# V of a quantised attention block: projected from its exact codes in place of split weights, and transposed by DMA

## The chip, the cores and the metric

One core of a Trainium2 chip runs the whole kernel in one launch. The metric is the device time of one execution in microseconds. Engines are named as in the profile: PE (TensorE matmuls), PEld (its weight loads), DVE (VectorE), ACT (ScalarE), POOL (GpSimd), SP (SyncE, which issues the DMAs).

## The reference, cut to what matters

```python
x = hidden_states                          # (4, 256, 512)
xn = layernorm(x)
q = xn @ dequant(q_codes, q_scales)        # 32 heads of 128
k = xn @ dequant(k_codes, k_scales)        # 8 heads of 128
v = xn @ dequant(v_codes, v_scales)        # 8 heads of 128
...
out = softmax(rope(q) @ rope(k).T * scale + causal_mask) @ v
s = out @ dequant(o_codes, o_scales)
g = silu(gelu(xn @ inter_w + inter_b) @ output_w + output_b)
return x + s * g
```

`dequant` is `(codes - 8) * scales`, where the codes are integers from 0 to 15 and there is one scale for each 128 input rows and each output column. The hidden size is 512, so every output column has four scales.

## The kernel before, in words

There are 1024 tokens (four sequences of 256) and eight groups g, one for each head of K and V with its four Q heads. fp32 products are made on PE from fp16 halves (hi and lo): hi x hi, hi x lo and lo x hi, written by `product` (lines 2410 to 2412). The normalised input is held transposed as `xnT_hi` and `xnT_lo`, with the hidden size on the partitions in four blocks.

Q and K are projected from exact codes. A code minus 8 is exact in fp16, so `project` (L2429, L2430) needs only two matmuls of 512 columns for each block k of 128 hidden rows: the codes are the stationary operand, xnT_hi and xnT_lo move. The four blocks cannot be summed in PSUM, as each has its own scales. So the four fills of a tile (one head, 512 tokens, transposed: head dimension on the partitions) go to the two banks `ps_proj` in turn; ACT copies fill 0 with its scale into `part` (`first_partial`, L980), and DVE adds fills 1 to 3 with theirs (`add_partial`, L1705). Then comes the rope: SP swaps the halves of the partitions by two DMAs (`swap`), POOL multiplies by the cosine, POOL or DVE by the sine (five of ten tiles each, in the list SINES_ON_POOL), POOL adds (L680), ACT takes the fp16 hi half and POOL the lo half (L692).

V goes another way. ACT reads the codes with a factor (`read_v`, L926), POOL multiplies them by the scales, which a DMA of 256 KB spreads over the partitions (`scale_v`, L632), ACT takes the hi half (`split_hi_v`, L934) and POOL the lo half (`split_lo_v`, L639). `project_v` then has tokens as the stationary operand and the weights moving: for each of four blocks of 128 tokens 4 x 3 matmuls of 128 columns, all in one bank. So V comes out with tokens on the partitions, as `attend` wants it. ACT takes the hi half out of the bank (`v_split_hi`, L1001), DVE the lo half (`v_split_lo`, L1720). V0 is the first 512 tokens, V1 the second.

Per group and sequence `scores` fills a bank for each of four heads, DVE masks and takes the maximum, ACT exponentiates, ACT and DVE write the probabilities as fp16 halves, and SP transposes them by DMA (`transpose_prob`, twelve blocks of 128 x 128 at a time). `attend` multiplies V by them, ACT and DVE split the result, `project_o` (L2524 to L2526, two halves of six 512-column matmuls per 128 tokens) adds it through `ps_o`. `ffn1` and `ffn2` of the feed-forward network are spread among this; half of the groups load w1, half w2.

Every engine runs a list of such steps that is written out by hand, one list for each engine, with semaphores between them; an engine waits at the step whose data isn't there. A steady group is one turn of a loop. The banks of `ps_proj` go round in the order of FILLS, and `bank_free` makes a fill wait until the fill two places earlier has been read:

```python
r = RING.index(Slot(name, part)) - 2
...
if name[0] in "KQ" and part == 0:
    pe.wait_ge(first_read, tile(g, name) + 1)
elif name[0] in "KQ":
    pe.wait_ge(added, 3 * tile(g, name) + part)
elif name[0] == "V":
    pe.wait_ge(v_lo_done, 2 * g + int(name[1]) + 1)
```

## Time and profile before

| | |
|---|---|
| Median of 3 runs | 706.63 us (706.52 to 706.89) |
| The profiled execution | 706.49 us |
| Its span, first to last instruction | 704.4 us |
| Mean granted TensorE clock | 0.999 of 2.4 GHz |
| PE busy | 664.1 us (94%), 4512 matmuls |
| DVE busy | 605.2 us (86%) |
| ACT busy | 503.3 us (71%) |
| POOL busy | 469.8 us (67%) |

The profile is of one execution. A busy time counts an engine as busy while at least one of its instructions is drawn; instructions of one engine overlap in their tails, so durations in a group add up to more than the busy time. An idle time has the instruction that ended it as its releaser. Between 67.7 and 651.8 us the kernel goes through seven turns of 83.3 to 83.6 us.

### The profile page before, as it was taken

How to read it: one execution, taken by the hardware profiler on the slowest of the kernel's cores; microseconds unless marked ns; L12 is line 12 of the kernel's file. 1: busy time of each engine (PE TensorE's matmuls, PEld its weight loads, DVE VectorE, ACT ScalarE, POOL GpSimd, SP SyncE). 2: the span in 40 equal slices, each digit the busy share in tenths (PEclk: the TensorE clock that was granted, in tenths of full speed). 3: DMA queues.
4: the chain of work that ended last, by engine and by line, in shares of the span. 5: the costliest groups of instructions: out<-in, count | busy, mean ns of one | idle time of the engine just before them, and what ended most of it. 6: DMA issues, size and time to landing. Idle time of an engine off the chain costs nothing.

```text
span 704.4 us, 14582 instructions
## 1 busy us (share of the span) xinstructions
PE 664.1 (94%) x4512; PEld 385.3 (55%) x4512; DVE 605.2 (86%) x1478; ACT 503.3 (71%) x1308; POOL 469.8 (67%) x372
## 2 busy tenths in 40 slices
PE   3789999999999999999999999999999999999996
PEld 2274657546475555746466464755647555574542
DVE  6879996798998988698998989779899889869997
ACT  4688875759579694777958686685957878387681
POOL 2998678294884957577693966939489483767700
PEclk9999999999999999999999999999999999999999
DMA  8767466436656464556556364563757645235624
GB/s 316 219 172 174 113 164 136 111 84 130 164 148 145 94 145 116 120 129 135 134 143 147 106 133 121 132 152 80 136 124 188 150 91 120 54 60 137 149 46 142
DMA packets 139275, 94.37 MB, mean 134 GB/s; under 512 B 105920, under 2 KB 106176, under 8 KB 139200
## 3 DMA queue, kind: packets, MB, share of 16 engines
q1 hardware_dynamic: 139056, 93.38, 54.9%
q8 instruction: 38, 0.62, 0.4%
q14 instruction: 37, 0.30, 0.1%
q10 hardware_dynamic: 144, 0.07, 0.0%
HBM read 45.18 MB, written 2.10 MB: 67 GB/s over the span
## 4 chain that ended last, share of the span: by engine, by line
PE 39%; DVE 23%; ACT 13%; POOL 10%; issue 10%; DMA 3%; SPq 1%; POOLq 0%; DVEq 0%; ACTq 0%
DVE part L1705 9%; PE ps_proj L2429 4%; PE ps_proj L2430 4%; PE ps_o L2524 4%; PE ps_o L2526 3%; PE ps_o L2525 3%; POOL rot L680 3%; DMA rope_sin<-part 3%; PE ps_o L2473 2%; PE ps_proj L2412 2%; PE ps_proj L2410 2%; PE ps_proj L2411 2%; POOL qT_lo L692 2%; PE ps_o L2475 2%; PE ps_o L2474 2%
## 5 line engine op out<-in xcount | busy, mean ns | idle before, releaser
L1705 DVE SCALAR_TENSOR_TENSOR part<-ps_proj,q_scale,part 128x512 f32<-128x512 f32 x192 | 143.2, 746 | 13.6 <-ACT part L980 4.7
L664 POOL TENSOR_TENSOR rot<-part,const 128x512 f32<-128x512 f32 x80 | 109.6, 1370 | 33.8 <-DVE part L1705 33.8
L680 POOL TENSOR_TENSOR rot<-rot,rope_sin 128x512 f32<-128x512 f32 x80 | 108.0, 1351 | 24.3 <-DVE rope_sin L1713 21.7
L2429 PE MATMUL ps_proj<-xnT_hi,wq_code 128*128 128x512 f16 x256 | 97.6, 381 | 12.1 <-DVE part L1705 10.5
L1752 DVE SCALAR_TENSOR_TENSOR prob<-ps_s,rowinv,prob 128x128 f16<-128x128 f32 (+1 forms) x256 | 93.1, 410 | 13.5 <-ACT prob L1021 13.4
L2524 PE MATMUL ps_o<-wb_hi,aT_hi 128*128 128x512 f16 x256 | 97.2, 380 | 2.8 <-DVE acc L1775 1.6
L2430 PE MATMUL ps_proj<-xnT_lo,wq_code 128*128 128x512 f16 x256 | 97.0, 379 | 0.0
L2526 PE MATMUL ps_o<-wb_hi,aT_lo 128*128 128x512 f16 x256 | 97.0, 379 | 0.0
L2525 PE MATMUL ps_o<-wb_lo,aT_hi 128*128 128x512 f16 x256 | 97.0, 379 | 0.0
L692 POOL TENSOR_TENSOR qT_lo<-rot,qT_hi 128x512 f16<-128x512 f32 x64 | 76.1, 1191 | 15.9 <-ACT qT_hi L994 15.7
L654 POOL TENSOR_TENSOR wb_lo<-b_stage,wb_hi 128x512 f16<-128x512 f32 x32 | 39.9, 1269 | 70.0 <-ACT wb_hi L949 69.5
L1008 ACT ACTIVATE ps_s<-ps_s,negmax 128x128 f32<-128x128 f32 x128 | 44.3, 346 | 46.9 <-DVE negmax L1732 46.0
L980 ACT ACTIVATE part<-ps_proj,q_scale 128x512 f32<-128x512 f32 x64 | 44.1, 689 | 39.2 <-PE ps_proj L2430 36.8
L2410 PE MATMUL ps_proj<-xnT_hi,w_hi 128*128 128x256 f16 x256 | 69.8, 273 | 0.3 <-DVE v_lo L1720 0.3
L2411 PE MATMUL ps_proj<-xnT_lo,w_hi 128*128 128x256 f16 x256 | 69.8, 273 | 0.0
L2412 PE MATMUL ps_proj<-xnT_hi,w_lo 128*128 128x256 f16 x256 | 69.8, 273 | 0.0
L994 ACT ACTIVATE qT_hi<-rot 128x512 f16<-128x512 f32 x64 | 40.5, 633 | 37.7 <-POOL rot L680 37.6
L2411 PE MATMUL ps_s<-kT_lo,qT_hi 128*128 128x128 f16 (+1 forms) x256 | 62.9, 246 | 0.0
L2410 PE MATMUL ps_s<-kT_hi,qT_hi 128*128 128x128 f16 (+1 forms) x256 | 56.6, 247 | 6.5 <-POOL qT_lo L692 6.3
L2412 PE MATMUL ps_s<-kT_hi,qT_lo 128*128 128x128 f16 (+1 forms) x256 | 62.5, 246 | 0.0
L1021 ACT ACTIVATE prob<-ps_s,rowinv 128x256 f16<-128x256 f32 x128 | 62.1, 485 | 0.0
L1713 DVE TENSOR_TENSOR rope_sin<-rope_sin,const 128x512 f32<-128x512 f32 x40 | 48.8, 1220 | 13.2 <-DMA rope_sin<-part 13.1
(113 smaller groups left out, 1889.9 us busy)
## 6 DMA issues: line engine op xcount, KB each, us to landing
code_ring<-codes SPq DMA_DIRECT2D x80, 256.0 KB, 3.2
rope_sin<-part SPq DMA_DIRECT2D x160, 128.0 KB, 2.4
scale_buf<-scales SPq DMA_DIRECT2D x40, 256.0 KB, 4.1
w_stage<-w SPq DMA_DIRECT2D x32, 256.0 KB, 3.1
yacc<-x SPq DMA_DIRECT2D x4, 512.0 KB, 5.3
pT<-prob SPq DMA_TRANSPOSE x64, 3.8
scale_buf<-x SPq DMA_DIRECT2D x1, 1024.0 KB, 6.1
b_stage<-x SPq DMA_DIRECT2D x1, 1024.0 KB, 5.7
```

Source lines behind the costliest of these rows:

```text
L664: nc.gpsimd.tensor_tensor(rot[:, n % SLOTS, :], part[:, n % SLOTS, :], cos_t, ALU.mult).then_inc(cos_done, 1)
L680: nc.gpsimd.tensor_tensor(rot[:, n % SLOTS, :], rot[:, n % SLOTS, :], rope_sin[:, n % SLOTS, :], ALU.add).then_inc(rope_done, 1)
L1705: nc.vector.scalar_tensor_tensor(out=part[:, n % SLOTS, :], in0=ps_proj[k % 2][:, :], scalar=scale, in1=part[:, n % SLOTS, :], op0=ALU.mul ...
L1752: last = nc.vector.scalar_tensor_tensor(out=prob16[:, p, 1, i, c], in0=ps_s[h][:, c], scalar=rowinv[:, h, st:st + 1], in1=prob16[:, p, 0, ...
L2410: nc.tensor.matmul(out, lh, rh, start=start and k == 0, stop=False)
L2411: nc.tensor.matmul(out, lh, rl, start=False, stop=False)
L2412: last = nc.tensor.matmul(out, ll, rh, start=False, stop=stop and k == n - 1)
L2429: nc.tensor.matmul(ps_proj[k % 2][:, :], w, xnT_hi[:, k, tokens], start=True, stop=False)
L2430: nc.tensor.matmul(ps_proj[k % 2][:, :], w, xnT_lo[:, k, tokens], start=False, stop=True).then_inc(fill_done, 1)
L2524: nc.tensor.matmul(ps_o[:, :], aT_hi[:, b % 2, h, q], wb_hi[:, h, :], start=h == 0, stop=False)
L2525: nc.tensor.matmul(ps_o[:, :], aT_hi[:, b % 2, h, q], wb_lo[:, h, :], start=False, stop=False)
L2526: last = nc.tensor.matmul(ps_o[:, :], aT_lo[:, b % 2, h, q], wb_hi[:, h, :], start=False, stop=h == HPG - 1)
```

## The change: what it does

V takes the way of Q and K. ACT reads its codes as they are; `project_v` makes four fills of two 512-column matmuls with the codes stationary, so V comes out transposed; ACT copies fill 0 with its scale into a new buffer `vT` and DVE adds fills 1 to 3 (`v_add_partial`). ACT takes the fp16 hi half in SBUF and POOL the lo half (`v_split_lo`, now on POOL), and one DMA transpose of eight 128 x 128 blocks (`transpose_v`) brings both halves to tokens on the partitions. The scaling and splitting of V's weights goes, with the DMA of its scales for each group; a small table `v_scale` is loaded once. FILLS has four places for each V tile, V0 between Q1 and Q2 and V1 between Q5 and Q6. The lists of all engines are written anew. SINES_ON_POOL stays as it is. SCORE_BANKS and OUTPUT_BANKS are names for the numbers of banks as they were, 4 and 1.

```diff
-SCALED = ["V", "B0", "B1", "B2", "B3"]
+SCALED = ["B0", "B1", "B2", "B3"]
...
-FILLS = ["K0", "Q0", "Q1", "Q2", "Q3", "V0", "V1", "F0", "K1", "Q4", "Q5", "Q6", "Q7", "F1"]
+FILLS = ["K0", "Q0", "Q1", "V0", "Q2", "Q3", "F0", "K1", "Q4", "Q5", "V1", "Q6", "Q7", "F1"]
...
+SCORE_BANKS, OUTPUT_BANKS = 4, 1
...
 RING = [Slot(name, part) for name in FILLS
-        for part in range(4 if name[0] in "KQ" else 2 if name[0] == "F" else 1)]
+        for part in range(2 if name[0] == "F" else 4)]
...
+            elif name[0] == "V" and part == 0:
+                pe.wait_ge(v_first_read, 2 * g + int(name[1]) + 1)
             elif name[0] == "V":
-                pe.wait_ge(v_lo_done, 2 * g + int(name[1]) + 1)
+                pe.wait_ge(v_added, 3 * (2 * g + int(name[1])) + part)
...
+            def transpose_v(g, m):
+                if not exists(g):
+                    return
+                sp.wait_ge(v_lo_done, 2 * g + m + 1)
+                after(sp, pv_done, 2 * unit(g - 1, 2 * m + 1) + 2)
+                sp.dma_start_transpose(v16[:, m, :, :, :].rearrange("p s t n -> p (s t) n"),
+                                       vT16[:, m, :, :].rearrange("p s n -> p (s n)")).then_inc(v_landed[m], 16)
...
-            def scale_v(g):
...
-            def split_lo_v(g):
+            def v_split_lo(g, m):
                 if not exists(g):
                     return
...
+                pool.wait_ge(v_hi_done, 2 * g + m + 1)
+                nc.gpsimd.tensor_tensor(vT16[:, m, 1, :], vT[:, :], vT16[:, m, 0, :], ALU.subtract
+                                        ).then_inc(v_lo_done, 1)
...
-                nc.scalar.activation(v_stage[:, :], code_ring[:, 1, :], ACT.Copy, bias=-8.0 * W_SCALE, scale=W_SCALE
+                after(act, v_filled, 8 * g)
+                nc.scalar.activation(wv_code[:, :], code_ring[:, 1, :], ACT.Copy, bias=-8.0, scale=1.0
                                      ).then_inc(v_read, 1)
...
-            def split_hi_v(g):
...
+            def v_first_partial(g, m):
+                if not exists(g):
+                    return
+                act.wait_ge(v_filled, 4 * (2 * g + m) + 1)
+                after(act, v_lo_done, 2 * g + m)
+                nc.scalar.activation(vT[:, :], ps_proj[0][:, :], ACT.Copy, scale=v_scale[:, KT_D * g:KT_D * g + 1]
+                                     ).then_inc(v_first_read, 1)
...
-                nc.scalar.activation(v_hi[:, 4 * m:4 * m + 4, :], ps_proj[RING.index(Slot(f"V{m}", 0)) % 2][:, :],
-                                     ACT.Copy, scale=V_EVAC).then_inc(v_hi_done, 1)
+                act.wait_ge(v_added, 3 * (2 * g + m) + 3)
+                after(act, v_landed[m], 16 * g)
+                nc.scalar.activation(vT16[:, m, 0, :], vT[:, :], ACT.Copy).then_inc(v_hi_done, 1)
...
-            def v_split_lo(g, m):
+            def v_add_partial(g, m, k):
...
+                dve.wait_ge(v_filled, 4 * (2 * g + m) + k + 1)
+                if k == 1:
+                    dve.wait_ge(v_first_read, 2 * g + m + 1)
+                else:
+                    dve.wait_ge(v_added, 3 * (2 * g + m) + k - 1)
+                nc.vector.scalar_tensor_tensor(out=vT[:, :], in0=ps_proj[k % 2][:, :],
+                                               scalar=v_scale[:, KT_D * g + k:KT_D * g + k + 1], in1=vT[:, :],
+                                               op0=ALU.mult, op1=ALU.add).then_inc(v_added, 1)
...
-            def project_v(g, m):
+            def project_v(g, m, k):
...
+                w, tokens = wv_code[:, P * k:P * k + P], slice(512 * m, 512 * m + 512)
+                nc.tensor.matmul(ps_proj[k % 2][:, :], w, xnT_hi[:, k, tokens], start=True, stop=False)
+                nc.tensor.matmul(ps_proj[k % 2][:, :], w, xnT_lo[:, k, tokens], start=False, stop=True
+                                 ).then_inc(v_filled, 1)
...
             def attend(g, b, p):
...
-                pe.wait_ge(v_lo_done, 2 * g + b // 2 + 1)
+                pe.wait_ge(v_landed[b // 2], 16 * g + 16)
...
-                first, second = v_hi[:, 2 * b, :], v_hi[:, 2 * b + 1, :]
+                first, second = (v16[:, b // 2, 0, 2 * (b % 2) + i, :] for i in range(2))
```

How the lists moved is shown at three places; a digit behind a bank's name is its number.

On PE before, V0 of group 2 (`ps_proj0<-wv_...`) stands behind the last fill of Q3:

```order
L2429 MATMUL ps_proj1<-xnT_hi,wq_code 128x512
L2430 MATMUL ps_proj1<-xnT_lo,wq_code 128x512
L2410 MATMUL ps_proj0<-wv_hi,xnT_hi 128x128
L2411 MATMUL ps_proj0<-wv_lo,xnT_hi 128x128
L2412 MATMUL ps_proj0<-wv_hi,xnT_lo 128x128
```

Fifteen more such threes follow in the same bank, without another step between them. In the change, on PE, V1 of group 2 (`wv_code`; `wb` and `aT` are the output projection) begins so:

```order
L2405 MATMUL ps_proj0<-xnT_hi,wv_code 128x512
L2406 MATMUL ps_proj0<-xnT_lo,wv_code 128x512
L2405 MATMUL ps_proj1<-xnT_hi,wv_code 128x512
L2406 MATMUL ps_proj1<-xnT_lo,wv_code 128x512
L2486 MATMUL ps_o0<-wb_hi,aT_hi 128x512
L2487 MATMUL ps_o0<-wb_lo,aT_hi 128x512
L2488 MATMUL ps_o0<-wb_hi,aT_lo 128x512
```

The three output matmuls come once more, then V's fills 2 and 3 in the two banks, and then again six output matmuls: V's fills are now pairs between halves of the output projection, and V1 stands behind Q5 and no longer behind V0.

On DVE before, the one step of V0 in group 2 (`v_lo`) stands between a low half of probabilities (`prob16`) and a mask step (`negmax`):

```order
L1782 SCALAR_TENSOR_TENSOR w1_lo<-w_stage,w1_hi 128x512
L1752 SCALAR_TENSOR_TENSOR prob16<-ps_s2,rowinv,prob16 128x128
L1752 SCALAR_TENSOR_TENSOR prob16<-ps_s2,rowinv,prob16 128x256
L1720 SCALAR_TENSOR_TENSOR v_lo<-ps_proj0,v_hi 128x512
L1730 ISA ps_s1,negmax<-ps_s1,const 128x128
L1730 ISA negmax 128x1
```

In the change, on DVE, V1 of group 2 has three additions:

```order
L1674 ISA negmax 128x1
L1664 SCALAR_TENSOR_TENSOR vT<-ps_proj1,v_scale,vT 128x512
L1732 SCALAR_TENSOR_TENSOR w2_lo<-w_stage,w2_hi 128x512
L1664 SCALAR_TENSOR_TENSOR vT<-ps_proj0,v_scale,vT 128x512
L1664 SCALAR_TENSOR_TENSOR vT<-ps_proj1,v_scale,vT 128x512
L1672 ISA ps_s3,negmax<-ps_s3,const 128x128
```

Three steps that read banks 1, 0 and 1 have taken the place of one, with a split of feed-forward weights (`w2_lo`) between the first two.

On SP in the change, the new transpose of V1 in group 2 stands behind two transposes of probabilities and ahead of the swap of the next group's K0:

```order
L320 DMA rope_sin<-part 64x512
L327 DMA_TRANSPOSE pT16<-prob16 128x12x128 x2
L336 DMA_TRANSPOSE v16<-vT16 128x8x128
L319 DMA rope_sin<-part 64x512
L320 DMA rope_sin<-part 64x512
```

Before, the list had no transpose of V; the swaps of rope halves (`rope_sin<-part`) stood behind the transposes of probabilities alone.

## Rows read from the trace of the kernel before

**Rows 1.** First part of the page: span; busy us, share of the span, count of each engine.

```profile
span 704.4 us, 14582 instructions
PE 664.1 (94%) x4512; PEld 385.3 (55%) x4512; DVE 605.2 (86%) x1478; ACT 503.3 (71%) x1308; POOL 469.8 (67%) x372
```

**Rows 2.** Windows, seven turns: busy us (count) of PE, PEld, DVE, ACT, POOL; clock, DMA.

```profile
67.70:151.10 83.40, 82.46 (x569) 48.62 (x566) 70.28 (x175) 59.48 (x161) 56.70 (x46) 1.00 0.55 127
151.10:234.70 83.60, 81.58 (x560) 47.35 (x558) 76.00 (x182) 63.09 (x165) 58.88 (x45) 1.00 0.57 135
234.70:318.00 83.30, 82.09 (x563) 47.99 (x564) 68.68 (x175) 59.57 (x158) 57.50 (x47) 1.00 0.55 126
318.00:401.40 83.40, 81.43 (x559) 47.29 (x559) 75.40 (x181) 62.97 (x165) 58.58 (x45) 1.00 0.56 135
401.40:484.90 83.50, 81.72 (x562) 47.95 (x562) 69.76 (x174) 59.42 (x158) 57.29 (x47) 1.00 0.56 125
484.90:568.40 83.50, 81.68 (x560) 47.26 (x558) 76.10 (x182) 64.05 (x167) 60.50 (x46) 1.00 0.60 137
568.40:651.80 83.40, 82.33 (x565) 48.31 (x566) 68.05 (x173) 60.27 (x159) 55.84 (x47) 1.00 0.44 95
```

**Rows 3.** PE in order of time, two stretches: start us, length us, instruction, idle before.

```profile
280.68 0.22 PE L2410 MATMUL ps_proj<-wv_hi,xnT_hi 128*128 128x128 f16 x1
...
283.36 0.22 PE L2410 MATMUL ps_s<-kT_hi,qT_hi 128*128 128x128 f16 x1
...
308.54 0.38 PE L2429 MATMUL ps_proj<-xnT_hi,wq_code 128*128 128x512 f16 x1
308.97 0.38 PE L2524 MATMUL ps_o<-wb_hi,aT_hi 128*128 128x512 f16 x1
310.26 0.38 PE L2429 MATMUL ps_proj<-xnT_hi,wq_code 128*128 128x512 f16 x1
```

**Rows 4.** Groups by line and shape, whole run: busy us, mean ns, idle before and releaser.

```profile
L2411 PE MATMUL ps_proj<-wv_lo,xnT_hi 128*128 128x128 f16 x256 | 43.6, 219 | 0.0
...
L1705 DVE SCALAR_TENSOR_TENSOR part<-ps_proj,q_scale,part 128x512 f32<-128x512 f32 x192 | 143.2, 746 | 13.6 <-ACT part L980 4.7 <-PE ps_proj L2430 2.7
...
L1720 DVE SCALAR_TENSOR_TENSOR v_lo<-ps_proj,v_hi 128x512 f16<-128x512 f32 x16 | 11.0, 685 | 3.0 <-ACT v_hi L1001 3.0
...
L980 ACT ACTIVATE part<-ps_proj,q_scale 128x512 f32<-128x512 f32 x64 | 44.1, 689 | 39.2 <-PE ps_proj L2430 36.8 <-DVE rope_sin L1713 2.3
...
L632 POOL TENSOR_TENSOR v_stage<-v_stage,scale_buf 128x512 f32<-128x512 f32 x8 | 10.6, 1327 | 27.0 <-ACT v_stage L926 27.0
```

**Rows 5.** DVE in order of time, start-up and a steady turn.

```profile
21.51 2.46 DVE L1705 SCALAR_TENSOR_TENSOR part<-ps_proj,q_scale,part 128x512 f32<-128x512 f32 x3
...
241.65 0.74 DVE L1705 SCALAR_TENSOR_TENSOR part<-ps_proj,q_scale,part 128x512 f32<-128x512 f32 x1
242.30 0.29 DVE L1730 CUSTOM_DVE_ANT_0 ps_s<-ps_s,const 128x128 f32<-128x128 f32 x1
```

**Rows 6.** PE in order of time, end of the start-up.

```profile
32.57 0.39 PE L2429 MATMUL ps_proj<-xnT_hi,wq_code 128*128 128x512 f16 x1 [1.45 <-DVE part L1705]
...
34.97 0.22 PE L2410 MATMUL ps_proj<-wv_hi,xnT_hi 128*128 128x128 f16 x1 [0.34 <-DVE part L1705]
...
37.91 0.23 PE L2410 MATMUL ps_s<-kT_hi,qT_hi 128*128 128x128 f16 x1
...
39.47 0.23 PE L2410 MATMUL ps_s<-kT_hi,qT_hi 128*128 128x128 f16 x1 [0.90 <-POOL qT_lo L692]
...
43.16 0.27 PE L2410 MATMUL ps_proj<-xnT_hi,w_hi 128*128 128x256 f16 x1 [0.34 <-DVE v_lo L1720]
```

**Rows 7.** Who waited for whom, whole run: us in total, times, longest.

```profile
PEld ps_proj L2429 <- DVE part L1705: 33.7, 59, 1.9
...
SPq L307 <- DVE part L1705: 186.6, 66, 6.2
```

**Rows 8.** DMA issues by line: count, KB each, median us to landing.

```profile
pT<-prob SPq DMA_TRANSPOSE x64, 3.8
```

More of the change, by code:

```diff
@@ L2713, in _ @@
             ffn1(1, 1, 0, 0)
-            scores(1, 2, 1)
             ffn1(1, 1, 0, 1)
@@ L2774, in _ @@
                 project_o(turn - 2, 3, 0, 0)
-                ffn1(turn - 1, 0, 1, 0)
-                ffn1(turn - 1, 0, 1, 1)
-                scores(turn - 1, 1, 1)
                 project(turn - 1, "K1", 0)
@@ L2813, in _ @@
                 ffn1(turn - 1, 1, 0, 0)
-                scores(turn - 1, 2, 1)
                 ffn1(turn - 1, 1, 0, 1)
@@ L2862, in _ @@
[L2862 to L2872 removed]
+            scores(6, 0, 0)
+            project(6, "Q3", 1)
+            ffn2(5, 1, 1, 0)
+            project(6, "Q3", 2)
+            scores(6, 0, 1)
@@ L2873, in _ @@
+            project(6, "Q3", 3)
+            ffn2(5, 1, 1, 1)
+            ffn1(6, 0, 0, 0)
+            ffn1(6, 0, 0, 1)
+            ffn1(6, 0, 1, 0)
+            attend(5, 3, 1)
+            ffn1(6, 0, 1, 1)
+            scores(6, 0, 2)
             project_o(5, 3, 0, 0)
-            ffn1(6, 0, 1, 0)
-            ffn1(6, 0, 1, 1)
-            scores(6, 1, 1)
             project(6, "K1", 0)
```

2353 lines of the change are left out of this document (1150 added, 1203 removed).

## The prediction

> **What bounds the kernel now.** I read the first part of the page, then windows cut at the turn of about 83.5 us, then PE in order of time, then the groups by line. The page has PE busy 664.1 of 704.4 us and DVE 605.2 [rows 1]. An average over start-up, seven alike turns and the end says little, so look at the windows [rows 2]: in every steady turn PE is without a recorded instruction for only 0.9 to 2.0 us of 83.4 (10.8 us in the seven, 584.1 less 573.3), while DVE has 7 to 15 us free, ACT about 20 and POOL about 25. The granted clock is 1.00 throughout. So in the turns it is PE's own work that sets the length, and DVE is second.
>
> One caution on those rows. A 512-column matmul is drawn 0.38 us long, yet PE starts the next one 0.215 us later: in the second stretch of [rows 3] two fill matmuls and six output matmuls take 310.26 - 308.54 = 1.72 us, 0.215 each. The drawn tail of 0.16 us hides that much of each wait, so PE really waits more than the 10.8 us. What it waits for is mostly DVE's additions out of the two projection banks: 33.7 us in 59 cases on the weight-load side [rows 7].
>
> **The change part by part.**
>
> *V on PE.* Removed: 16 V tiles of 48 matmuls of 128 columns (768; [rows 4] has one of the three forms with its 256). A tile takes 283.36 - 280.68 = 2.68 us in a turn without a wait in it [rows 3], 55.8 ns for a matmul; all sixteen 42.9 us. Added: 16 tiles of four fills, each fill two matmuls of 512 columns. Eight such matmuls are exactly the 1.72 us above; sixteen tiles 27.5 us. Nothing covers PE's work in the turns, so this counts: **-15.4 us**, 0.96 a tile. The columns say the same: 48 x 128 = 6144 for a tile before, 8 x 512 = 4096 now.
>
> *The evacuation.* A V tile was one bank, read once by ACT and once by DVE. It is now four fills in the two alternating banks, each added into vT. DVE loses 16 instructions of 0.685 us (11.0) and gets 48 like the Q additions of 0.746 us [rows 4] (35.8): +24.8 us by durations, 3.1 a group. In sequence it is a little less, since a Q addition not tied to the one before gives way after 242.30 - 241.65 = 0.65 us [rows 5]. What is that worth on PE's path? The seven windows give a slope. The three turns with a fuller DVE (76.0, 75.4, 76.1, mean 75.8 us) have 1.94 us of PE idle, the four others (mean 69.2 us) 1.25 us: 0.69 us more idle for 6.6 us more DVE, 0.10 us for each. As the drawn tails hide a part of every wait I double that to 0.21. So 3.1 x 0.21 = 0.65 us a group, **+5.2 us** over eight. The bounds: nothing, if the additions only fill DVE's 7 to 15 us [rows 2]; the full 24.8 us, if DVE's free time cannot be used. I take the slope because it is measured between turns of this very kernel, and it lies nearer to nothing because DVE has more than 3.1 us free in every turn.
>
> The Trainium skill (Trainium Kernel Development and Optimization, section Best Practices) warns that faster TensorE work does not speed up the evacuation of PSUM. By that warning the sum would be the third rival's below. The trace differs so far: [rows 2] show PE, not the engines that empty its banks, with the least free time.
>
> *The fills' pace.* One V tile cannot be emptied faster than ACT's first copy (0.69 us, [rows 4]) and three additions that depend on each other. Three Q additions in a row last 2.46 us [rows 5], so they start (2.46 - 0.75) / 2 = 0.855 us apart. That is 0.69 + 2.46 = 3.15 us against 1.72 us on PE: back to back, PE would lose up to 1.43 us a tile, 22.9 us over sixteen. The order of PE shown above puts a half of the output projection (six matmuls, 1.29 us by [rows 3]) between fills 1 and 2 and another after fill 3, so in the turns PE has 1.72 + 2.58 = 4.30 us of work against 3.15. I take 0 and keep 22.9 as the other end.
>
> *ACT and POOL.* Per V tile ACT copies the first fill and then the fp16 half, in place of one copy of the bank, and the hi half of the weights goes. Counting both copies at 0.689 us and nothing removed, it is at most 22 us, 2.8 a group, beside 20 us of free ACT time in a turn [rows 2]: 0. Were ACT without that slack, 22 us would be the price. POOL loses 16 products of 128x512 (8 of them at 1.33 us, [rows 4]; the other 8 are the low halves of the weights) and gets 16 subtractions of the same shape: 0, with 23 us free in a turn.
>
> *DMA and SP's queue.* Eight 256 KB scale loads go; 16 transposes of eight blocks come, where the probabilities' have twelve blocks and land in 3.8 us [rows 8]. Each stands on SP's queue ahead of rope swaps (third piece of the order above). It waits for POOL's low half, which stands in POOL's order before the ropes whose swaps follow, and SP itself has time: it waits 186.6 us for the swaps' data [rows 7]. I take 0. Bounds: the issue of one transpose held up by nothing, against a full 3.8 us before each of 16 swaps, 61 us if every one met a rope without slack; that end stays out of the range, as it needs all sixteen and SP's free time speaks against one. V is read by attend much later: in the change's list V1 stands before Q6, and its first reader behind Q6, Q7, four ffn1 steps and the next group's K0, most of a quarter of a turn.
>
> *Start-up.* Here PE is paced by DVE (1.45 us wait at 32.57 [rows 6]). V0 costs 37.91 - 34.97 = 2.94 us there; paced by additions 0.855 us apart it will cost about 2.6, so group 0 gains some 1.0 us less than the 1.9 I booked. On the other side POOL's first rope steps come 2.6 us earlier without two V products, and PE's 0.90 us wait for qT_lo at 39.47 [rows 6] should shrink. I book 0 for the pair, with 1 us either way.
>
> *New orders.* SINES_ON_POOL is the same list, so the sine products cost nothing new. The rest of the shifts exchange neighbours among steps whose work is unchanged; I book 0; as bounds, a third of the 10.8 us of idle in the seven turns may go (-3.6), or half as much again may come (+5.4).
>
> Sum: 706.5 (the profiled execution: span 704.4 and 2.1 around it) - 15.4 + 5.2 = **696.3 us**. The median shown is 706.63, 0.14 above that execution, which I neglect.
>
> **The rivals.**
> 1. *No new waits.* DVE takes the 3.1 us out of its free time, and the start-up loses its wait for qT_lo and part of the 1.45 us: 706.5 - 15.4 - 2 = 689. For it: DVE's free time. Against: fuller turns do show more PE idle.
> 2. *Half of the V tiles wait for their own additions*, where another DVE step falls between them, as w2_lo does in the order of DVE shown: 8 x 1.43 = 11.4 us on top of no slope: 706.5 - 15.4 + 11.4 = 702.5.
> 3. *DVE's order becomes the bound: slower.* If DVE's free time in a turn (83.4 - 72.0 = 11.4 us on average) is all waits for prior work that cannot shrink, a turn grows by 3.1 us instead of falling by 1.9: 706.5 + 24.8 = 731; it decides from the point where the added waits exceed the 1.9 us (15.4 / 8) that PE gives back in a turn, so where DVE's free time cannot go below the 8.3 us (11.4 - 3.1) that an unchanged turn would leave it. For it: 84 to 91 per cent DVE in the windows. Against: turns at 76.1 us of DVE have 7.4 us free and are no longer than the others [rows 2]. The Trainium skill's sentence on evacuation, above, is this rival's rule.
> 4. *The change doesn't do what it says on the path.* PE reaches the scores behind V earlier and merely waits longer for POOL's qT_lo there: 706, no change. Against: V no longer stands at those scores, and the wait at them is short.
>
> **How the numbers follow.** The slope case 0.58, rival 1 0.17, rival 2 0.14, rival 3 0.07, rival 4 0.04. A measurement of this kernel tells a change of about 0.2% (1.4 us) from none. Faster by more than that: 0.89 (the first three); within: 0.04; slower: 0.07. The likeliest case is 696.3; its own range, by the bounds on start-up and orders, is 691 to 701. The range that leaves out no more than 2 in 10 runs from just below rival 1 to above rival 2: 687 to 704.
>
> **What would show it.** In the profile after: 128 V matmuls of 512 columns in place of 768 of 128; PE busy down by 13 to 16 us; a turn of 81.5 to 83 us with DVE busy 74 to 76; PE idle in a turn 1.5 to 2.5 us; V's addition 48 times at about 0.75 us; V transposes landing in under 4 us, with no attend waiting for one. Wrong would be: turns as long as before with DVE nearly full (rival 3), long waits before the V fills for vT (rival 2), or swaps late behind a transpose.

## The result, and the profile of the changed kernel

The changed kernel takes 685.75 us (median of 4 runs, 684.32 to 689.0), the kernel before 706.64 beside it: a ratio of 0.971, 95% interval 0.9676 to 0.9745. It is faster, by about 20.9 us where 10.3 were forecast, and below the range. The profiled execution took 685.82 us.

The first part of the page, to be read against [rows 1]:

```profile
span 684.0 us, 13464 instructions
PE 644.8 (94%) x3872; PEld 353.5 (52%) x3872; DVE 611.7 (89%) x1510; ACT 515.0 (75%) x1319; POOL 465.9 (68%) x372
```

PE lost 640 matmuls, as the change says. DVE rose by only 6.5 us, though V's additions alone were priced at +24.8. Windows cut at the turns of the changed kernel, from one group's K0 to the next, in the columns of [rows 2]:

```profile
126.30:206.90 80.60, 79.13 (x482) 44.06 (x480) 75.62 (x184) 63.98 (x167) 58.25 (x46) 1.00 0.64 145
206.90:288.00 81.10, 79.35 (x482) 43.94 (x481) 72.40 (x182) 61.59 (x161) 56.67 (x46) 1.00 0.59 131
288.00:367.20 79.20, 78.87 (x481) 43.87 (x480) 74.25 (x182) 63.10 (x165) 58.26 (x45) 1.00 0.61 147
367.20:447.40 80.20, 79.27 (x481) 43.95 (x480) 71.89 (x182) 61.84 (x161) 56.94 (x46) 1.00 0.58 132
447.40:527.90 80.50, 79.09 (x481) 44.18 (x480) 74.01 (x183) 63.47 (x165) 57.03 (x45) 1.00 0.69 152
527.90:608.50 80.60, 79.10 (x481) 43.98 (x480) 72.14 (x185) 61.14 (x160) 56.56 (x45) 1.00 0.48 100
```

A turn is 80.4 us (482.2 / 6) against 83.4. DVE is busy 73.4 us in it against 72.0: 1.4 more, not 3.1. Now the groups by line and shape of the changed kernel, with the idle time before them and who ended it:

```profile
L1645 DVE SCALAR_TENSOR_TENSOR part<-ps_proj,q_scale,part 128x512 f32<-128x512 f32 x192 | 143.0, 745 | 8.9 <-ACT part L909 3.6 <-PE ps_proj L2394 2.8
L2393 PE MATMUL ps_proj<-xnT_hi,wq_code 128*128 128x512 f16 x256 | 97.5, 381 | 9.8 <-DVE part L1645 5.2 <-ACT part L909 2.6 <-DVE vT L1664 1.4
L1672 DVE CUSTOM_DVE_ANT_0 ps_s<-ps_s,const 128x128 f32<-128x128 f32 x128 | 37.3, 291 | 5.2 <-PE ps_s L2376 4.9
L1653 DVE TENSOR_TENSOR rope_sin<-rope_sin,const 128x512 f32<-128x512 f32 x40 | 36.9, 922 | 2.5 <-DMA rope_sin<-part 2.4
L1664 DVE SCALAR_TENSOR_TENSOR vT<-ps_proj,v_scale,vT 128x512 f32<-128x512 f32 x48 | 35.8, 745 | 4.1 <-PE ps_proj L2406 2.5
L2374 PE MATMUL ps_s<-kT_hi,qT_hi 128*128 128x128 f16 x128 | 28.1, 220 | 1.1 <-POOL qT_lo L624 1.0
L2405 PE MATMUL ps_proj<-xnT_hi,wv_code 128*128 128x512 f16 x64 | 24.3, 380 | 2.4 <-DVE part L1645 1.3 <-DVE vT L1664 1.1
```

The three of these lines that count have these partners in the kernel before, in the same view; they were not among the rows shown:

```profile
L1713 DVE TENSOR_TENSOR rope_sin<-rope_sin,const 128x512 f32<-128x512 f32 x40 | 48.8, 1220 | 13.2 <-DMA rope_sin<-part 13.1
L1730 DVE CUSTOM_DVE_ANT_0 ps_s<-ps_s,const 128x128 f32<-128x128 f32 x128 | 37.4, 292 | 20.3 <-PE ps_s L2412 20.3
L2410 PE MATMUL ps_s<-kT_hi,qT_hi 128*128 128x128 f16 x128 | 28.3, 221 | 6.5 <-POOL qT_lo L692 6.3
```

What is to be seen: the scores (L2410, now L2374) no longer wait for the low half of the rotated queries from POOL, 6.3 to 1.0 us. DVE no longer waits for scores to mask (20.3 to 5.2) nor for swapped halves (13.2 to 2.5), and its sine products are shorter, 1220 to 922 ns, 11.9 us in all. On the weight-load side the same reading, to be put beside [rows 7]:

```profile
PEld ps_proj L2393 <- DVE part L1645: 17.4, 28, 1.6
...
PEld ps_s L2374 <- POOL qT_lo L624: 7.2, 19, 1.1
PEld ps_proj L2393 <- DVE vT L1664: 6.7, 13, 1.1
```

PE's load of Q weights waits 17.4 us for DVE where it waited 33.7, and 6.7 us for V's additions.

As drawn tails hide a part of each wait, PE is counted here from start to start, between its first and its last row: the distance from one PE row to the next start, less the usual 0.2157, 0.109 or 0.0558 us for a matmul of 512, 256 or 128 columns (0.109 for each of the 32 fp32 ones of the start-up), is waiting, or a matmul that runs slower. By that count PE's work fell from 642.0 to 626.8 us (-15.2, where 15.4 were booked) and its waits from 46.8 to 41.4 (-5.4, where +5.2 were booked). The waits did not change evenly: in the first 90 us they rose from 18.7 to 21.0, behind it they fell from 28.1 to 20.4.

### The profile page after: what moved, and what is told of

The parts are those of the page before. It is cut to its first block, busy times and chain, and to the rows that moved or that the text cites. A ratio compares the mean times of both kernels' runs of the same rounds, so it can differ in the third digit from the quotient of the medians.

```text
span 684.0 us, 13464 instructions
## 1 busy us (share of the span) xinstructions
PE 644.8 (94%) x3872; PEld 353.5 (52%) x3872; DVE 611.7 (89%) x1510; ACT 515.0 (75%) x1319; POOL 465.9 (68%) x372
## 4 chain that ended last, share of the span: by engine, by line
PE 55%; DVE 24%; issue 7%; ACT 5%; POOL 4%; DMA 3%; SPq 1%; POOLq 0%; DVEq 0%; ACTq 0%
DVE part L1645 7%; PE ps_proj L2393 6%; PE ps_proj L2394 6%; PE ps_o L2486 5%; PE ps_o L2488 5%; PE ps_o L2487 5%; DVE prob L1694 4%; PE ps_o L2434 3%; PE ps_o L2436 3%; PE ps_o L2435 3%; DMA rope_sin<-part 2%; PE ps_proj L2374 2%; PE ps_proj L2376 2%; PE ps_proj L2375 2%; PE ps_s L2374 2%
## 5 line engine op out<-in xcount | busy, mean ns | idle before, releaser
L596 POOL TENSOR_TENSOR rot<-part,const 128x512 f32<-128x512 f32 x80 | 107.7, 1347 | 52.0 <-DVE part L1645 51.7
L624 POOL TENSOR_TENSOR qT_lo<-rot,qT_hi 128x512 f16<-128x512 f32 x64 | 77.6, 1214 | 21.7 <-ACT qT_hi L923 21.6
L2374 PE MATMUL ps_proj<-xnT_hi,w_hi 128*128 128x256 f16 x256 | 69.8, 273 | 0.3 <-DVE part L1645 0.3
L603 POOL TENSOR_TENSOR rope_sin<-rope_sin,const 128x512 f32<-128x512 f32 x40 | 52.7, 1318 | 24.3 <-DMA rope_sin<-part 24.2
L965 ACT ACTIVATE aT_hi<-ps_pv 128x512 f16<-128x512 f32 x64 | 38.6, 604 | 31.2 <-PE ps_pv L2472 31.2
L1674 DVE CUSTOM_DVE_ANT_0 ps_s<-ps_s,const 128x256 f32<-128x256 f32 x128 | 59.3, 463 | 0.0
L586 POOL TENSOR_TENSOR wb_lo<-b_stage,wb_hi 128x512 f16<-128x512 f32 x32 | 37.0, 1172 | 32.0 <-ACT wb_hi L878 31.9
L2374 PE MATMUL ps_s<-kT_hi,qT_hi 128*128 128x128 f16 (+1 forms) x256 | 56.5, 246 | 1.1 <-POOL qT_lo L624 1.0
```

Source lines behind the costliest of these rows:

```text
L596: nc.gpsimd.tensor_tensor(rot[:, n % SLOTS, :], part[:, n % SLOTS, :], cos_t, ALU.mult).then_inc(cos_done, 1)
L2374: nc.tensor.matmul(out, lh, rh, start=start and k == 0, stop=False)
```

## The experiments

Five theories stood at first: A, PE's work counts in full, V's additions cost nothing and the new lists take waits off by themselves; B, the prediction's reason, 0.21 us for each us of DVE work, with something else giving it back; C, new V and new lists are worth something only together; D, DVE's order, or more widely the engines that empty PE's banks, is the bound; E, only V's place in the lists matters. Later ones are named where they come. The times, each beside runs of the kernel before on the same chip, and the profiled run of each:

| run | time, us | ratio to before, 95% | PE work, waits | DVE busy |
|---|---|---|---|---|
| before | 706.64 | | 642.0, 46.8 | 605.2 |
| changed | 685.75 | 0.971 (0.9676 to 0.9745) | 626.8, 41.4 | 611.7 |
| new V, old lists, old place | 763.1 | 1.0785 (1.0757 to 1.0814) | 626.8, 120.5 | 620.6 |
| new V, old lists, new place | 771.77 | 1.0911 (1.0885 to 1.0937) | 626.8, 127.3 | 626.4 |
| old V, new lists, one bank | 711.62 | 1.0062 (1.0042 to 1.0082) | 642.0, 52.4 | 589.8 |
| old V, new lists, two banks | 705.72 | 0.9979 (0.9964 to 0.9995) | 642.0, 45.7 | 588.9 |
| changed, V's additions twice | 702.22 | 0.9928 (0.9903 to 0.9952) | 626.8, 57.0 | 636.9 |
| changed, V's additions cut | 686.26 | 0.9699 (0.9674 to 0.9723) | 626.8, 42.0 | 589.3 |
| changed, V's hi fills only | 686.28 | 0.9707 (0.9684 to 0.973) | 612.9, 54.9 | 611.0 |
| changed, both cuts at V | 686.76 | 0.9713 (0.9692 to 0.9734) | 612.9, 57.2 | 591.1 |
| changed, spare DVE work | 717.88 | 1.0148 (1.0122 to 1.0174) | 626.8, 73.2 | 666.7 |
| before, spare DVE work | 737.93 | 1.044 (1.0425 to 1.0456) | 642.0, 78.1 | 651.8 |
| before, V of two terms | 704.82 | 0.9972 (0.9956 to 0.9988) | 627.7, 60.4 | 602.1 |
| changed, Q3's copy earlier | 687.01 | 0.972 (0.9705 to 0.9734) | 626.8, 42.5 | 615.4 |
| changed, output short on PE | 689.16 | 0.9762 (0.9729 to 0.9795) | 599.1, 70.1 | 609.7 |
| changed, aT_lo short on DVE | 685.95 | 0.9701 (0.968 to 0.9721) | 626.8, 42.1 | 586.6 |
| changed, both of these | 675.16 | 0.9547 (0.9521 to 0.9573) | 599.1, 58.1 | 583.2 |
| changed, rot_lo short on POOL | 686.13 | 0.9704 (0.9682 to 0.9727) | 626.8, 41.9 | 608.2 |
| before, output short on PE | 698.22 | 0.9868 (0.9836 to 0.99) | 614.4, 65.4 | 598.8 |
| before, both of these | 692.55 | 0.9793 (0.9778 to 0.9807) | 614.4, 60.7 | 572.9 |

### The new V in the old lists

Edit, in the place of the four list steps of V (here V0 of group 2 on PE and DVE; ACT, POOL and SP likewise):

```diff
-                project_v(2, 0)
+                project_v(2, 0, 0)
+                project_v(2, 0, 1)
+                project_v(2, 0, 2)
+                project_v(2, 0, 3)
...
-                v_split_lo(2, 0)
+                v_add_partial(2, 0, 1)
+                v_add_partial(2, 0, 2)
+                v_add_partial(2, 0, 3)
```

> The new V (projected from codes, halves transposed by DMA) put into the lists of the kernel before, in which V0 and V1 stand near the first scores of a group; two vT buffers, so that no V1 waits for V0's low half. Theory A (the missing time is the lists'): V's shorter PE work counts in full and its 48 additions cost PE nothing, so 706.6 - 15.4 = 691 us. Theory B (the prediction's reason, the additions cost PE 0.21 us for each us of DVE work, and something else gave it back): 706.6 - 15.4 + 5.2 = 696.4 us. Theory C (the new V is worth something only with the new lists, since its fills back to back wait for their additions): about 1.4 us a tile more than A, 691 + 16 x 1.4 = 713 at most, 702 if it is half of the tiles.

Measured 763.1 us, beyond even C's end of 713. V's fills stand back to back, and the page's line of them is:

```profile
L2498 PE MATMUL ps_proj<-xnT_hi,wv_code 128*128 128x512 f16 x64 | 30.5, 476 | 45.2 <-ACT vT L1023 24.0
```

45.2 us of idle time before V's fills, 24 of it for ACT's first copy, which waits in ACT's list behind other work. So the prediction's bound for the fills' pace, 22.9 us, was if anything low: it counted ACT's copy and the additions at their lengths, and nothing for the copy's place in ACT's list. (The mean granted clock of this run was 0.959, so a part of the 120.5 us counted as waits is slower matmuls: an estimated 20 us behind the first 90, from the matmuls there that take twice their usual distance.) The same V was then put at its new place, ahead of Q2 and Q6, with all else in the old order:

```diff
                 project(turn, "Q1", 3)
+                project_v(turn, 0, 0)
+                project_o(turn - 1, 2, 1, 0)
+                project_v(turn, 0, 1)
+                project_v(turn, 0, 2)
+                project_o(turn - 1, 2, 1, 1)
+                project_v(turn, 0, 3)
                 project(turn, "Q2", 0)
-                project_o(turn - 1, 2, 1, 0)
-                project_o(turn - 1, 2, 1, 1)
                 project(turn, "Q2", 1)
```

> The new V in the lists of the kernel before, but with its fills where the new lists have them (ahead of Q2 and of Q6, apart by halves of the output projection) and not back to back near the scores. Theory E (V's place is what matters, the other shifts are worth little): 686 to 692 us. Theory A (the other shifts matter: the first scores of a group, no longer behind V, wait for POOL's qT_lo in the old order): 697 to 710 us.

Measured 771.77 us, at a mean granted clock of 0.967: theory E is out, and A's price was far too small. The groups by line of this run show why:

```profile
L2467 PE MATMUL ps_s<-kT_hi,qT_hi 128*128 128x128 f16 x128 | 28.7, 224 | 38.6 <-POOL qT_lo L721 38.5
...
L2498 PE MATMUL ps_proj<-xnT_hi,wv_code 128*128 128x512 f16 x64 | 24.8, 388 | 11.8 <-ACT vT L1023 5.4 <-DVE vT L1759 3.9 <-DVE part L1740 2.4
```

V's own waits shrink to 11.8 us, but the scores that stood beside V now wait 38.5 us for qT_lo. In the old lists V covered that wait. Both placements are ours, one of many each, so 763 and 772 are not the price of "old lists" in general; that the wait for qT_lo comes out from behind V is the point.

### The old V in the new lists

```diff
-FILLS = ["K0", "Q0", "Q1", "Q2", "Q3", "V0", "V1", "F0", "K1", "Q4", "Q5", "Q6", "Q7", "F1"]
+FILLS = ["K0", "Q0", "Q1", "V0", "Q2", "Q3", "F0", "K1", "Q4", "Q5", "V1", "Q6", "Q7", "F1"]
...
-            def project_v(g, m):
+            def project_v(g, m, t):
```

Here `t` is one block of 128 tokens, which stands where the changed kernel has fill t.

> The old V (weights scaled and split, one bank a tile, 768 matmuls of 128 columns) put into the new lists: its four token blocks stand where the new lists have V's four fills. Theory A (the lists by themselves remove waits, above all that of the scores for POOL's qT_lo): 706.6 - 5.5 = 701 us. Theory B (the lists gave back 5.2 us of added DVE cost as well): 696 us. Theory C (lists are worth something only with the new V): 706 us or more.

Measured 711.62 us, in C's range, with 16.9 us of waits ahead of Q2 and Q6 for V's low half: the whole tile sits in one bank, and the next fill in that bank follows at once. That is a price of this construction, so it was built again with two blocks in each bank:

```diff
-                bank_free(pe, g, f"V{m}", 0)
+                if t % 2 == 0:
+                    bank_free(pe, g, f"V{m}", t // 2)
...
-                last = product(out[:, P * t:P * t + P], [
+                last = product(ps_proj[t // 2][:, P * (t % 2):P * (t % 2) + P], [
```

> The old V in the new lists once more, but each V tile as two token blocks in one projection bank and two in the other, emptied by two shorter instructions each on ACT and DVE. In the run with one bank PE waited 16.9 us for V's low half ahead of Q2 and Q6 (0.5 us in the kernel before); its other waits came to 32 us against 43 in the kernel before. Theory A (the lists by themselves take about 11 us of waits off, and the one bank hid it): 711.6 - 15 = 696 to 699 us. Theory C (the waits only change places; the lists need the new V): 705 to 712 us.

Measured 705.72 us, 1.5 us below the kernel before by the ratio (0.0021 x 706.8): in C's range. The scores' wait is gone here too:

```profile
L2345 PE MATMUL ps_s<-kT_hi,qT_hi 128*128 128x128 f16 x128 | 28.1, 220 | 1.7 <-POOL qT_lo L601 1.6
```

Behind the first 90 us PE waits 19.9 us against 28.1: there the lists alone take 8.2 us off. In the first 90 it waits 25.7 against 18.7, so that little is left. Most of this loss lies with the old V in its new, earlier place. PE waits there for the low half of V's split weights on POOL, which the new V doesn't have, and ahead of the next Q fill for `v_lo`, which no longer reads a bank in the new V, and in two stretches of 5 us the granted clock (third figure from the end) is 0.71 and 0.61, a mix of its levels of 1.2 and 2.4 GHz, where the kernels before and after show 1.00; PE was busy for 2.0 us of the first. The rows are of the waits in the first 90 us, then of windows:

```profile
PE ps_proj L2345 <- POOL wv_lo L548: 2.7, 1, 2.7
PE ps_proj L2364 <- DVE v_lo L1643: 2.6, 1, 2.6
...
25.00:30.00 5.00, 2.01 (x16) 1.52 (x17) 2.92 (x5) 0.20 (x1) 4.86 (x5) 0.71 0.88 248
30.00:35.00 5.00, 4.99 (x44) 4.46 (x43) 1.67 (x4) 1.86 (x4) 5.00 (x5) 0.61 0.32 101
```

With these lists fixed, the new V then takes 705.72 to 685.75: 20 us, of it 15.2 PE work and 4.3 waits. The waits go in the first 90 us alone (25.7 to 21.0); behind it they stay (19.9 and 20.4).

### What V's additions cost

```diff
+                nc.vector.scalar_tensor_tensor(out=spare[:, :], in0=ps_proj[k % 2][:, :],
+                                               scalar=v_scale[:, ...], in1=vT[:, :], op0=ALU.mult, op1=ALU.add)
                 nc.vector.scalar_tensor_tensor(out=vT[:, :], in0=ps_proj[k % 2][:, :], ...
```

> The changed kernel with each of V's 48 additions done twice on DVE, the first into a spare tile that nobody reads: 48 x 0.65 to 0.745 = 31 to 36 us more DVE work at the same places. Theory A (DVE work at these places is covered by its free time): 684 to 688 us. Theory B (0.21 us on PE's path for each us): 685.8 + 6.5 to 7.5 = 692 to 693 us. Theory D (DVE's order is the bound): 717 us or more.

Measured 702.22 us: 16.5 us for 25.2 us more of DVE busy time, between B and D. The wait is at one place, Q2 and Q6, whose fills follow V in the banks (16.7 us, where the changed kernel has 1.4):

```profile
L2397 PE MATMUL ps_proj<-xnT_hi,wq_code 128*128 128x512 f16 x256 | 97.7, 382 | 22.8 <-DVE vT L1668 16.7 <-DVE part L1646 5.4
```

The other way:

```diff
-                nc.vector.scalar_tensor_tensor(out=vT[:, :], in0=ps_proj[k % 2][:, :], ..., in1=vT[:, :],
+                nc.vector.scalar_tensor_tensor(out=vT[:, 0:1], in0=ps_proj[k % 2][:, 0:1], ..., in1=vT[:, 0:1],
```

> The changed kernel with V's 48 additions cut to one column of 512, which leaves the sums of V's other 511 columns at their first term (that part of the computation is left out). About 48 x 0.65 = 31 us less DVE work. Theory A: 684 to 687 us, since DVE's additions of V cost nothing. Theory B: 685.8 - 6.5 = 679 us. Theory D: 655 us.

Measured 686.26 us: 22.4 us less on DVE and no gain. The additions as they stand cost nothing, as A has it; twice as long they cost.

### Does PE's work set the time?

```diff
-                nc.tensor.matmul(ps_proj[k % 2][:, :], w, xnT_hi[:, k, tokens], start=True, stop=False)
-                nc.tensor.matmul(ps_proj[k % 2][:, :], w, xnT_lo[:, k, tokens], start=False, stop=True
+                nc.tensor.matmul(ps_proj[k % 2][:, :], w, xnT_hi[:, k, tokens], start=True, stop=True
```

> The changed kernel without the 64 matmuls of V's codes with the low half of the tokens (that part of V's product is left out): 64 x 0.215 = 13.8 us less of PE's work, nothing else touched. Theory A (after the change PE's own work still sets the time): 685.8 - 13.8 = 672 us, at most 676 if V's fills now wait for their additions. Theory D (the engines that empty PE's banks set it): 684 to 686 us.

Measured 686.28 us: no gain, against A and near D's price. PE's waits rose by 13.5 us, nearly the 13.8 us of the removed matmuls. The two that grew most are one for DVE, which empties `ps_o` (0.8 us in the changed kernel), and one for POOL's low halves (1.0):

```profile
PE ps_o L2485 <- DVE acc L1717: 6.6, 13, 0.8
...
PE ps_s L2374 <- POOL qT_lo L624: 4.3, 8, 1.1
```

Now the two cuts together:

> The changed kernel with both cuts at once: V's additions of one column on DVE, and V's fills without the matmul of the low half of the tokens (both parts of V's sums are left out). Alone, neither moved the time (686.3 us each, beside 685.8). Theory G (PE's work and the order behind DVE are two limits of the same length, so that taking one away leaves the other): both together give what PE saves, 12 to 14 us: 672 to 676 us. Theory H (a third thing sets the time, the rope's chain over POOL or the transfers): 684 to 687 us again.

Measured 686.76 us, as theory H has it: a third thing sets the time. Which it is, the run does not show. Taken away at V's place, neither PE's nor DVE's work counts, singly or together. The groups by line of this run (V's addition last):

```profile
L2485 PE MATMUL ps_o<-wb_hi,aT_hi 128*128 128x512 f16 x256 | 97.3, 380 | 9.1 <-DVE acc L1717 7.3 <-DVE aT_lo L1704 1.1 <-DVE acc L1714 0.4
...
L2374 PE MATMUL ps_s<-kT_hi,qT_hi 128*128 128x128 f16 x128 | 28.3, 221 | 3.2 <-POOL qT_lo L624 3.2
...
L1664 DVE SCALAR_TENSOR_TENSOR vT<-ps_proj,v_scale,vT 128x1 f32<-128x1 f32 x48 | 10.3, 214 | 6.5 <-PE ps_proj L2405 5.0
```

The largest new wait is that of the output projection for `acc` in its single bank `ps_o`, 7.3 us: V's fills stand between the halves of that projection, and cover it. That a second bank would free it was not tried.

The same cut in the kernel before, at V's old place:

```diff
-                    last = product(out[:, P * t:P * t + P], [
...
+                    for k in range(KT_D):
+                        nc.tensor.matmul(out[:, P * t:P * t + P], xnT_hi[:, k, c], wv_hi[:, P * k:P * k + P],
...
+                        last = nc.tensor.matmul(out[:, P * t:P * t + P], xnT_hi[:, k, c], wv_lo[:, P * k:P * k + P],
```

> The kernel before without the third matmul of V's product, low half of the tokens by high half of the weights (that part of V's sums is left out): 256 matmuls of 128 columns by 55.8 ns, 14.3 us of PE's work at V's old place, nearly what the change takes away (15.4). Theory of the prediction (PE's work counts in the kernel before): 706.8 - 14.3 = 692.5 us. Theory K (at its old place V covers the scores' wait for POOL's qT_lo, so less of it only makes that wait longer): 703 to 707 us.

Measured 704.82 us: 2.3 us by the run beside it, of 14.3 taken away. Theory K holds, and the line that shows it is the scores' wait, 6.3 us in the kernel before:

```profile
L2410 PE MATMUL ps_s<-kT_hi,qT_hi 128*128 128x128 f16 x128 | 28.4, 222 | 17.1 <-POOL qT_lo L692 17.1
```

### Is DVE's order a limit?

```diff
+                nc.vector.scalar_tensor_tensor(out=spare[:, 2 * (b % 2) + p, :], in0=sin_t[:, 0:384], scalar=1.0,
+                                               in1=sin_t[:, 0:384], op0=ALU.mult, op1=ALU.add)
```

This stands behind each `aT_split_lo`, in the changed kernel first and then in the kernel before.

> The changed kernel with a spare instruction of 384 columns on DVE behind each of the 64 low halves of the attention output, spread over the whole turn and read by nobody: about 64 x 0.5 = 32 us of DVE work, as much as doubling V's additions, which cost 16.5 us. Theory A (DVE's free time takes what does not stand between a fill and the next fill of its bank): 686 to 689 us. Theory B (each us on DVE costs PE 0.21 to 0.5 us wherever it stands): 692 to 702 us. Theory D: 717 us.

Measured 717.88 us: 32 us more. The group of it is longer than thought, and the waits are on DVE at the projection's banks:

```profile
L2396 PE MATMUL ps_proj<-xnT_hi,wq_code 128*128 128x512 f16 x256 | 97.7, 382 | 17.0 <-DVE part L1646 11.6 <-ACT part L910 2.8 <-DVE vT L1665 1.4
...
L1708 DVE SCALAR_TENSOR_TENSOR spare<-const 128x384 f16<-128x384 f32 x64 | 61.1, 955 | 0.0
```

DVE's busy time rose by 55.0 us, so 0.58 us for each us, and not 0.21; the time is the one that D gave. Not all of the price need be DVE's: the spare instruction reads two inputs in SBUF, and POOL's busy time rose beside it, by 9.0 us (465.9 to 474.9) here and by 8.9 in the next run. The last section shows how such instructions meet POOL's; the two shares were not separated.

> The kernel before with the spare DVE instruction of 384 columns behind each of the 64 low halves of the attention output, which added 55 us of DVE work and 32 us of time to the changed kernel (0.58 us for each). Theory of the prediction (the slope of 0.21 read off its turns): 706.8 + 55 x 0.21 = 718 us. Theory L (the kernel before has no more room on DVE than the changed one): 706.8 + 32 = 739 us.

Measured 737.93 us: 30.8 us more for 46.6 us of DVE (651.8 - 605.2), 0.66 for each. Theory L holds. DVE had no more room in the kernel before than in the changed one.

### Cuts away from V

Two edits, one on PE, one on DVE; the third run has both, the fourth cuts POOL's `rot_lo` to `[:, 0:32]` instead.

```diff
+                    if h % 2:
                         last = nc.tensor.matmul(out[:, :], aT_lo[:, b % 2, h, q], wb_hi[:, h, :], ...
...
+                w = 16 if g else S
-                nc.vector.scalar_tensor_tensor(out=aT_lo[:, b % 2, o, :], ...
+                nc.vector.scalar_tensor_tensor(out=aT_lo[:, b % 2, o, 0:w], ...
```

> The changed kernel with one of the six matmuls of each half of the output projection left out (the low half of the attention output of every second head is not added): 128 x 0.215 = 27.5 us less of PE's work, spread over the turn and away from V. If PE's work sets the floor everywhere but at V: 685.8 - 27.5 = 658 us. If the floor is DVE's order or POOL's rope: 683 to 686 us. Between: the part of the turn in which PE is the limit.

> The changed kernel with the low half of the attention output cut to 16 of 256 columns a head from the second group on (that part is left out): 56 instructions of 0.68 us, some 30 us less DVE work, at the very places where 55 us more cost 32. If DVE's order sets the floor: 685.8 - 0.58 x 30 = 668 us. If DVE only becomes a limit once it gets more work than it has now: 684 to 687 us.

> f1 and f2 together: 27.5 us less on PE and some 30 us less on DVE, both away from V. If PE and DVE set the floor in turn: about 658 us, more gain than the two alone add up to. If something else does: 680 us or more.

> The changed kernel with POOL's low halves of K and Q cut to 32 of 512 columns from the second group on (that part is left out): 70 instructions of 1.23 us, some 70 us less POOL work, in the chain from the rope to the scores. If that chain sets the floor (scores wait for qT_lo in all the runs with a shorter V): 670 us or less, 1 us or more off each of the 16 score tiles' waits. If POOL has room: 684 to 687 us.

Measured 689.16 us (686.7 to 691.8), 685.95, 675.16 and 686.13. Of 27.6 us less on PE nothing came (the time is above all that was expected), of 25.1 less on DVE nothing, and of both together 10.6: by these times PE and DVE stand beside each other as limits in the changed kernel away from V, and the next comes 11 us lower. The second run meets the expectation that DVE becomes a limit only with more work than it has; the third lies between its two. But the wait that grew most in the first run is neither's: the scores wait for POOL's low halves, 1.0 us in the changed kernel, and in the third run still 8.0:

```profile
PE ps_s L2374 <- POOL qT_lo L624: 9.0, 13, 1.2
```

So POOL's chain may be a limit beside the two. The fourth run, with POOL 64 us less busy and nothing gained, does not rule that out: a cut of PE alone and one of DVE alone gained nothing either, and a cut of POOL together with PE was not run. The same cuts of PE, and of PE and DVE, in the kernel before:

> The kernel before with one of the six matmuls of each half of the output projection left out (the low half of the attention output of every second head is not added): 27.5 us less of PE's work, away from V. The prediction's first step (PE's own work sets the time in the turns): 706.8 - 27.5 = 679 us, or 680 to 690 with some of it lost to waits. Two limits of the same length (PE, and the order behind DVE): 703 to 707 us.

> The same, and with the low half of the attention output cut to 16 of 256 columns a head from the second group on (left out as well): some 25 us less on DVE on top. Two limits of the same length: both together gain what they gained in the changed kernel, some 11 us: 694 to 698 us. If the old lists' own waits (scores for POOL's qT_lo, which no cut of PE or DVE touches) set the time: 701 to 706 us.

Measured 698.22 and 692.55 us: 9.1 and 14.8 us by the runs beside them. So PE's work away from V counted a third in the kernel before, neither in full nor nothing: the first time lies between its two expectations, the second 1.5 us below its range.

### The start-up

In the changed kernel PE waits 2.35 us for ACT's copy of Q3, and ACT's list had waited just ahead of it (PE, then ACT, in order of time):

```profile
33.46 0.38 PE L2394 MATMUL ps_proj<-xnT_lo,wq_code 128*128 128x512 f16 x1
36.19 0.39 PE L2393 MATMUL ps_proj<-xnT_hi,wq_code 128*128 128x512 f16 x1 [2.35 <-ACT part L909]
```

```profile
32.15 0.61 ACT L886 ACTIVATE w_hi<-w_stage 128x512 f16<-128x512 f32 x1
34.92 0.63 ACT L923 ACTIVATE qT_hi<-rot 128x512 f16<-128x512 f32 x1 [2.16 <-POOL rot L612]
35.46 0.67 ACT L909 ACTIVATE part<-ps_proj,q_scale 128x512 f32<-128x512 f32 x1
```

```diff
+            first_partial(0, "Q3")
             rot_hi(0, "Q1")
-            first_partial(0, "Q3")
```

> The changed kernel with one exchange in ACT's start-up list: the first copy of Q3 stands ahead of Q1's high half, which waits 2.16 us for POOL there, while PE waits 2.35 us for that copy. If the start-up's wait is worth its length: 685.8 - 2.3 = 683.5 us. If the next thing in line (qT_lo of Q0, DVE's additions) takes its place: 685 to 686 us.

Measured 687.01 us, no gain. The wait took another name at nearly the same time, as PE's row shows:

```profile
35.98 0.23 PE L2374 MATMUL ps_s<-kT_hi,qT_hi 128*128 128x128 f16 x1 [1.68 <-POOL qT_lo L624]
```

## Why the prediction was wrong

The forecast was 696.3 us. The missing 10.5 us are, by the count from start to start, 5.2 of waits that were booked and did not come and 5.4 of waits that went; PE's work itself fell as booked, within 0.2. The waits went in the turns, and the lists took them.

**What bounds the kernel now** is where it failed first. The step read "in the turns it is PE's own work that sets the length". PE was indeed without a recorded instruction for only 0.9 to 2.0 us of a turn [rows 2], but that did not make its work the price of the turn. 14.3 us of it taken away at V gave 2.3, 27.6 elsewhere 9.1. A nearly full PE stood beside a DVE order that had little room (0.66 us for each us added) and beside scores that would wait for POOL. The signs were in the trace: DVE's additions behind 33.7 us of weight-load waits [rows 7], and a wait for qT_lo right behind V.

**V on PE**: -15.4 booked, -15.2 by the count. Size right; the reason, "nothing covers PE's work in the turns, so this counts", holds at most with the new lists, and there only down to the changed kernel's V, as 13.8 us less gave nothing more. In the old ones V was itself the cover. That the full size came off is so in part luck: it took the lists, which were priced at nothing.

**The evacuation**: +5.2 booked, nothing came. V's additions last 745 ns as priced (0.746) and there are 48, but cutting them to one column gave nothing. The slope of 0.21 was read between turns that differ in more than DVE's work; set up by experiment it is 0.58 to 0.66 for work between other steps (with whatever POOL adds to it), 0.65 if V's additions are doubled (16.5 / 25.2), and 0 for taking V's away. DVE's work is not worth one price.

**New orders**: booked as 0 with bounds of -3.6 and +5.4. This is the step that failed most. Behind the first 90 us the new lists take 8.2 us of PE's waits off with the old V and 7.7 with the new one, more than twice the bound, which was a third of the drawn idle time in the turns and so left out the waits under the drawn tails. In the whole time the order and the work hang together: the lists alone gave 1.5 us, as the old V pays in their start-up; a V shorter by 14.3 us in the old lists gave 2.3, and the new V itself lost there; the change as a whole gave 20.9. What the runs show of the way is that the lists take V away from the scores and bring POOL's low halves in time (6.3 to 1.0 us, and 1.6 with the old V), and that PE's saving then arrives as time (705.72 to 685.75). Which exchanges among the many do it was not separated. The lists also gave DVE back what the additions took: its free time in the span fell from 99.2 to 72.3 us, by fewer waits, and its sine products, booked as costing nothing new, became 11.9 us shorter.

**The fills' pace** at 0 was right for the new order: V's fills wait 1.1 us for vT. Back to back in the old lists they waited 45.2 us, more than the bound of 22.9. **ACT and POOL** at 0: nothing in the runs speaks against it. That 64 us less on POOL changed nothing is no proof, as cuts of PE or of DVE alone changed nothing either. **DMA** at 0 stands as far as the rows show; V's transposes land in 3.5 us, and attend's waits without a shown releaser are 5.4 us on the weight-load side in both kernels, though on PE's own side 2.4 against 0.3:

```profile
pT<-prob SPq DMA_TRANSPOSE x64, 3.8
...
v<-vT SPq DMA_TRANSPOSE x16, 3.5
```

**Start-up**: booked 0 with 1 us either way; PE's waits in the first 90 us rose by 2.3. The wait for qT_lo went as expected, that for ACT's copy came.

**The rivals.** "No new waits" (689) gave the nearest time; its first reason held, DVE had the room for V's additions, its second did not, as the start-up got worse. That it came so near is in part luck: the waits went in the turns. "The change doesn't do what it says on the path" described what a shorter V does in the old lists: PE reaches the scores earlier and waits for qT_lo (704.82 us, where the rival said 706). "DVE's order becomes the bound" named a limit that counts when work is added. What it missed is that the same lists shortened DVE's own waits; its "84 to 91 per cent DVE in the windows" should read 82 to 91 (68.05 of 83.40 us, [rows 2]). The Trainium skill (Trainium Kernel Development and Optimization, section Best Practices) says that TensorE tiling speeds up compute but not PSUM evacuation, and the prediction took that for faster TensorE work of any kind. The run with V's hi fills only agrees in part: with 13.8 us less on PE the wait for `ps_o` to be emptied rose from 0.8 to 6.6 us, but that for POOL's qT_lo, which empties no bank, rose too, from 1.0 to 4.3. Of the signs named, the additions' count and length and the transposes came as told; PE's busy time fell by 19.3, not 13 to 16, a turn is 80.4 us, not 81.5 to 83, with DVE busy 73.4 us in it, not 74 to 76, and PE idle 1.2 (482.2 less 474.8, over six), not 1.5 to 2.5.

Left open is what sets the time at V's two places in the changed kernel, where cuts of PE and DVE together gave nothing, and whether POOL's chain to the scores is a limit there. The wait for the single output bank is the largest that grew there, but no run took it away.

## What to carry to other kernels

A fully busy engine isn't yet the bound: before booking a saving in full, ask which wait would appear at that very place if the work were gone, and look at who reads behind it. Engines at the same limit can give nothing for a cut of either and something for a cut of both (here 0, 0 and 10.6 us), so a cut of one engine that gains nothing does not yet show that this engine has room. Price a change of the work in the order in which it will run: the new V gave 20 us in the new lists and lost time in both old ones that were tried. A slope for an engine's work should come from work added at the place in question, not from a comparison of turns.

## What was not expected of the hardware

The same sine product on DVE (128x512 fp32, both inputs in SBUF) took from 0.67 to 1.82 us. With no POOL instruction beside it, it took 0.67 to 0.69 us every time, 5 of 40 cases in the kernel before and 14 of 40 in the changed one; the longer ones all overlap a POOL instruction. Two cases of the kernel before, the first with the POOL row that stands beside it (DVE and POOL in order of time):

```profile
404.03 1.48 DVE L1713 TENSOR_TENSOR rope_sin<-rope_sin,const 128x512 f32<-128x512 f32 x1
...
248.30 0.69 DVE L1713 TENSOR_TENSOR rope_sin<-rope_sin,const 128x512 f32<-128x512 f32 x1 [2.58 <-DMA rope_sin<-part]
```

```profile
403.70 1.26 POOL L664 TENSOR_TENSOR rot<-part,const 128x512 f32<-128x512 f32 x1
```

The POOL instruction ends at 404.96, and DVE's ends 0.55 us later, at 405.51: it looks as if it had waited for POOL's and then run. In 52 of the 61 cases with a POOL instruction beside them, over both kernels, the product ends 0.55 us behind the POOL instruction that was running when it started; the one product that started ahead of POOL's took 0.68 us. The Trainium skill (SBUF — State Buffer, section Who interferes with whom) has this as a rule: a DVE instruction with two SBUF inputs contends with a GpSimd instruction that reads SBUF, and the issue order decides which of the two waits. The rows agree. With the old V in the new lists the products took 868 ns on average, so their 11.9 us less came with the order of the lists and not with V.
